# Half 1's row weighing, the low halves of the products and a few searches placed on other engines or at other times

**Trace summary.** How to read it: one execution, slowest core, us unless ns; L and a number is a source line. 1 busy time by engine, 2 the same in 40 slices (tenths; PEclk the granted TensorE clock), 3 DMA queues, 4 the chain that set the end, 5 groups by cost and what they waited for, 6 DMA issues and landing times. The chain is left out here.

```text
span 426.2 us, 7446 instructions
## 1 busy us (share of the span) xinstructions
PE 387.2 (91%) x2323; PEld 226.8 (53%) x2323; DVE 310.9 (73%) x771; ACT 179.7 (42%) x360; POOL 114.9 (27%) x142
## 2 busy tenths in 40 slices
PE   3997599899974999679899998999999999999995
PEld 0675246444453645345455655656556655665663
DVE  2779999999999567998897688566655545555554
ACT  1436877222427445335454453453332233223321
POOL 7702704566621604336344541000000000000000
PEclk9997599999996599999999999999999999999999
DMA  7999310373422245425455541203212221222121
GB/s 177 177 248 200 67 40 3 98 219 116 140 85 74 64 158 153 135 86 179 131 171 157 168 149 51 74 2 100 98 53 71 74 68 58 71 74 66 59 73 49
DMA packets 46520, 45.12 MB, mean 106 GB/s; under 512 B 6236, under 2 KB 37916, under 8 KB 46494
## 3 DMA queue, kind: packets, MB, share of 16 engines
q1 hardware_dynamic: 35740, 37.67, 29.1%
q0 software_dynamic: 8832, 5.24, 8.1%
q10 hardware_dynamic: 1922, 1.88, 1.5%
HBM read 42.03 MB, written 4.98 MB: 110 GB/s over the span
## 5 line engine op out<-in xcount | busy, mean ns | idle before, releaser
L1053 PE MATMUL bank<-early,gu 128*128 128x512 f16 x768 | 176.2, 379 | 2.8 <-DVE arena L1672 2.6
L1053 PEld LDWEIGHTS bank<-early,gu 128*128 128x128 f16 (+1 forms) x768 | 74.6, 98 | 82.0 <-issue 4.7
L514 ACT ACTIVATE arena<-arena 128x512 f16<-128x512 f32 (+1 forms) x66 | 41.5, 629 | 145.7 <-DVE arena L1686 145.7
L1077 PE MATMUL bank<-dp,arena 128*128 128x256 f16 (+1 forms) x768 | 94.2, 273 | 6.6 <-DVE arena L1696 6.6
L1077 PEld LDWEIGHTS bank<-dp,arena 128*128 128x128 f16 x768 | 74.6, 98 | 29.5 <-DVE arena L1696 9.5
L1672 DVE TENSOR_TENSOR arena<-arena,bank 128x512 f32<-128x512 f32 (+1 forms) x66 | 45.1, 684 | 42.9 <-PE bank L1053 34.3
L1696 DVE TENSOR_TENSOR arena<-arena 128x512 f16<-128x512 f32 (+1 forms) x66 | 46.8, 710 | 33.9 <-ACT arena L514 33.9
L425 POOL TENSOR_TENSOR gu<-stage,gu 128x512 f16<-128x512 f32 x32 | 39.1, 1222 | 73.8 <-ACT dp L514 73.8
L947 PE MATMUL bank<-gu,arena 128*128 128x512 f16 x256 | 57.7, 380 | 0.5 <-ACT arena L514 0.5
L1686 DVE TENSOR_TENSOR arena<-arena,early 128x512 f32<-128x512 f32 x64 | 48.8, 762 | 9.3 <-DVE arena L1672 3.6
L729 ACT ACTIVATE arena<-bank 128x512 f32<-128x512 f32 (+1 forms) x66 | 38.6, 587 | 15.4 <-PE bank L1053 15.4
(11 more groups left out here) (194 smaller groups left out, 349.8 us busy)
## 6 DMA issues: line engine op xcount, KB each, us to landing
early<-token_weights SPq DMA_DIRECT2D x126, 128.0 KB, 2.9
stage<-in_gu_t SPq DMA_DIRECT2D x32, 256.0 KB, 2.7
gu<-in_masks_t POOLq DMA_DIRECT2D x16, 256.0 KB, 23.2
stage<-in_dp_t SPq DMA_DIRECT2D x32, 128.0 KB, 2.8
dp<-gu SPq DMA_DIRECT2D x15, 128.0 KB, 2.3
routed_rows<-arena SPq DMA_DIRECT2D x1, 1536.0 KB, 17.8
arena<-routed_rows ACTq DMA_DIRECT2D x4, 384.0 KB, 5.1
expert_rows<-arena SPq DMA_DIRECT2D x6, 256.0 KB, 2.1
```

Of the source, the lines that this page charges most:

```text
L514: return nc.scalar.activation(dst, src, ACT.Copy, scale=scale)
L1053: last = mm(dst[0:m, :], w, x16[:, h, b, c, :], start=(k == 0), stop=(k == 3 * C - 1))
L1077: last = mm(dst, inter16[0:m, s, a, k * P:(k + 1) * P], w, start=(q is None and j == 0 and k % 2 == 0), stop=True, skip_group_check=True)
```

**Old kernel.**

| what | us |
| --- | --- |
| median of 3 runs (range) | 428.79 (428.5 to 429.07) |
| the profiled execution, and its span in the trace | 427.94, 426.2 |
| TensorE busy (share of the span) | 387.2 (91%) |
| VectorE busy | 310.9 (73%) |
| ScalarE busy | 179.7 (42%) |
| GpSimd busy | 114.9 (27%) |

**Reference program.**

```
x = x + tanh(gx0) * softmax(layernorm(sim0(norm(x), ctx)))       # per row of 256
x = x + tanh(gf0) * top1_w * (norm(x) @ (ternary(weight) * scale * mask[top1 expert]))   # 32 experts, top 1
x = x + tanh(gx1) * ((1-g) * norm(x) + g * (A + A^T) / 2)        # A: sigmoid of the 76 largest of each row of sim1(ctx)
x = x + tanh(gf1) * (sum over 64 experts of W * down(silu(gate(x)) * up(x)) + shared expert)  # top 8 of 64
```

**Change tried.**

1. **Loop over half 0, low halves of the products.** `low_step(n)` for n < 33 goes from VectorE to GpSimd, with the wait of `down(n)` on it and a wait of `weigh_step(n)` on the low step of n-2. Half 1's stay on VectorE under a semaphore of their own (`ilo1_ready`).
2. **Half 1's rows.** The weight of each row is applied by ScalarE (`weigh_rows`, two tiles in step 2 and two in step 3); GpSimd multiplies by the scale and adds to X tile by tile in steps 2 to 5 (`add_rows`); VectorE takes the moments of one tile in each of steps 5 to 8 (`rows_stats`, then `rows_ask`). Before, VectorE did all of it, four tiles at a time, in steps 4, 5 and 6.
3. **Pair weights.** `high_half` and `low_half` of pair n+4 are made in step n from step 6 on, where high_half of pair n+8 was made from step 2 on; `load_pair` moves with them. `low_half` of a step stands behind `low_step` on GpSimd.
4. **End of the dense part.** The eight searches there (`find(3)`, two gaps in `dense_rows(14, 2)`, `find(3)`) are gone; the loop has four searches in steps 2 to 4 and from 9 on, three in 5 to 8. ScalarE's and GpSimd's work on pairs 6 and 7 stands behind that on the dense rows.
5. **Dense part, start.** The first instruction of `dense_rows(0)` to `(2)` is done by ScalarE (`started`).
6. **Front.** The load of b_k is SP's first instead of ACT's third; TensorE makes `similar(0)` and `similar(1)` ahead of `router_mean` and `sim1(0, 1)`; VectorE has `find(8)` ahead of `similarity(0)`, the routers' centring behind it, and `find(4)` for `find(3)` ahead of `attend(0)`.

```diff
 # SP
+            sp.dma_start(wk_sb[DC:DC + 1, :], b_k.rearrange("(a d) -> a d", a=1)).then_inc(attn_in, 16)
...
-                if n < PAIRS - 10:
-                    load_pair(10 + n)
+                if 4 <= n < PAIRS - 6:
+                    load_pair(6 + n)
...
             def add_rows(t):
-                pool.wait_ge(part_added, 2 * t + 2)
+                if t < HT:
+                    pool.wait_ge(part_added, 2 * t + 2)
+                else:
+                    pool.wait_ge(zw_ready, t - HT + 1)
                 m = steps(nc.gpsimd.tensor_tensor(Z[:, t, :], Z[:, t, :], scale_sb[:, :], ALU.mult))
                 steps.need(m)
                 nc.gpsimd.tensor_tensor(X[:, t, :], X[:, t, :], Z[:, t, :], ALU.add).then_inc(rows_added, 1)
+            def low_step(n, s, m=P):
+                pool.wait_ge(inter_ready, n + 1)
+                pool.wait_ge(ihi_ready, n + 1)
+                nc.gpsimd.tensor_tensor(inter16[0:m, s, 1, :], inter[0:m, s, :], inter16[0:m, s, 0, :], ALU.subtract
+                                        ).then_inc(ilo_ready, 1)
...
             gather()
-            for q in range(10, PAIRS):
-                low_half(q)
-                if q == 16:
+            low_step(0, 1, I1)
+            low_step(1, 0)
+            for n in range(2, NS):
+                low_step(n, (n + 1) % 2)
+                if n == 8:
                     rsqrt(6, HT)
-            rsqrt(7, HT)
+                if n < 2 + HT:
+                    add_rows(n + 2)
+                elif n + 4 < PAIRS:
+                    low_half(n + 4)
+                if n == 24:
+                    rsqrt(7, HT)
...
+            def started(i):
+                act.wait_ge(dense_ready, i + 1)
+                act.wait_ge(members_ready, 1)
+                copy(Z[:, i, :], ps_dense[i][:, 0:D], c_mem[:, i, 0:1]).then_inc(first_part, 1)
...
+            def weigh_rows(*tiles):
+                for t in tiles:
+                    act.wait_ge(y_in[t - HT], 16)
+                    copy(Z[:, t, :], Z[:, t, :], wtop[:, t:t + 1]).then_inc(zw_ready, 1)
...
                 high_step(n, s)
-                if n + 8 < PAIRS:
-                    high_half(n + 8)
+                if 2 + HT <= n < PAIRS - 4:
+                    high_half(n + 4)
+                if n == 2:
+                    weigh_rows(HT, HT + 1)
+                if n == 3:
+                    weigh_rows(HT + 2, HT + 3)
...
-                if n == 10:
+                if n == 12:
                     mix_rows(1)
...
+            similar(0)
+            similar(1)
             router_mean()
-            similar(0)
             sim1(0, 1)
-            similar(1)
...
-            find(3)
-            dense_rows(DENSE - 2, 2)
+            dense_rows(DENSE - 2)
+            dense_rows(DENSE - 1)
             rows_stats(2)
-            find(3)
-            dense_rows(DENSE - 1)
-            rows_scale(0, HT - 1)
+            rows_scale(HT - 1)
...
             weigh_step(0, 1, I1, first=True)
-            low_step(0, 1, I1)
             weigh_step(1, 0, first=True)
-            low_step(1, 0)
...
                 gate_up(n, s)
-                find(2)
-                if n == 4:
-                    rows_scale(1, *tiles_of(1))
-                if n == 5:
-                    rows_add(*tiles_of(1))
-                if n == 6:
-                    rows_moments(1)
-                if n == 9:
+                find(4 if n in (2, 3, 4) or n > 8 else 3)
+                if 5 <= n < 5 + HT:
+                    rows_stats(n - 1)
+                if n == 8:
+                    rows_ask(1)
+                if n == 11:
                     rows_affine(1)
...
-                    rows_mix(1)
+                    rows_mix(1, HT, HT + 1)
                 if n == 24:
+                    rows_mix(1, HT + 2, HT + 3)
                     rows_moments(1)
...
-                low_step(n, s)
-                find(2)
```

More of the change, by code:

```diff
@@ L494, in _ @@
                 add_parts(t, 0)
-                if t == 2:
-                    low_half(6)
-                    low_half(7)
                 add_parts(t, 1)
                 add_rows(t)
+            low_half(6)
+            low_half(7)
             rsqrt(4, HT)
@@ L675, in _ @@
             grouped(2)
+            started(0)
             grouped(3)
+            started(1)
             high_half(2)
-            high_half(3)
+            started(2)
             router_rows(1)
@@ L681, in _ @@
             router_exp(1)
+            high_half(3)
             sim1_rows(1, 0, 1)
@@ L1067, in down @@
             def down(n, s, q, m=P):
-                pe.wait_ge(ilo_ready, n + 1)
+                if isinstance(n, int) and n < NS:
+                    pe.wait_ge(ilo_ready, n + 1)
+                else:
+                    pe.wait_ge(ilo1_ready, n + (1 - NS))
                 for k in range(HT):
@@ L1390, in dense_rows @@
                 dve.wait_ge(dense_ready, i + 1)
-                steps.need(members_mark[0])
+                dve.wait_ge(members_ready, 1)
                 if bp:
                     dve.wait_ge(dense_free, max(OWN.index(j) + 1 for j in range(i) if ORDER[j][1] == k))
-                if bp == 0:
+                m = 0
+                if i < STARTED:
+                    dve.wait_ge(first_part, i + 1)
+                elif bp == 0:
                     m = steps(v.tensor_scalar(sums, src[:, 0:D], c_mem[:, k, 0:1], None, ALU.mult))
@@ L1462, in rows_sym, with rows_scale @@
                                 ps_sym[h][k][:, :], ALU.add).then_inc(sym_added, 1)
-            def rows_scale(h, *tiles):
-                if h == 0:
-                    dve.wait_ge(late_in, 16 * 4)
-                for t in tiles:
-                    if h == 0:
-                        dve.wait_ge(dense_free, len(OWN))
-                        rows_mark[0] = steps(v.tensor_tensor(Z[:, t, :], Z[:, t, :], scale_sb[:, :], ALU.mult))
-                    else:
-                        dve.wait_ge(y_in[t - HT], 16)
-                        rows_mark[0] = steps(v.scalar_tensor_tensor(Z[:, t, :], Z[:, t, :], wtop[:, t:t + 1],
-                                                                    scale_sb[:, :], ALU.mult, ALU.mult))
+            def rows_scale(t):
+                dve.wait_ge(late_in, 16 * 4)
+                dve.wait_ge(dense_free, len(OWN))
+                rows_mark[0] = steps(v.tensor_tensor(Z[:, t, :], Z[:, t, :], scale_sb[:, :], ALU.mult))
             def rows_add(*tiles):
@@ L1485, in rows_stats @@
             def rows_stats(t):
-                dve.wait_ge(rows_added, t + 1)
+                dve.wait_ge(rows_added, t + 1 if t < HT else t)
                 m = steps(moments(X[:, t, :], t))
@@ L1490, in rows_stats, with rows_ask @@
                 rows_mark[0] = steps(v.bn_aggr(mv[:, t, :], bn[:, t, :]))
+            def rows_ask(h):
+                rows_mark[1] = asked[0]
+                asked[0] += 1
+                steps.need(rows_mark[0])
+                v.tensor_scalar(var_in[:, rows_mark[1], :], mv[:, HT * h:HT * h + HT, 1], 1.0, EPS, ALU.mult, ALU.add
+                                ).then_inc(var_ready, 1)
             def rows_var(t):
@@ L1511, in rows_affine, with rows_mix @@
                 v.tensor_scalar(mix[:, 1, :], mix[:, 0, :], 1.0, None, ALU.add).then_inc(mix_ready, 1)
-            def rows_mix(h):
+            def rows_mix(h, *tiles):
                 dve.wait_ge(sym_added, 2 * h + 2)
-                for t in tiles_of(h):
+                for t in tiles or tiles_of(h):
                     dve.wait_ge(mixed, t + 1)
@@ L1586, in _ @@
             mask_weights(0)
[L1587 to L1590 removed]
+            find(8)
             dve.wait_ge(norm_in, 16 * 2)
@@ L1685, in weigh_step @@
                     dve.wait_ge(ihi_ready, n - 1)
+                    if isinstance(n, int) and n < NS + 2:
+                        dve.wait_ge(ilo_ready, n - 1)
                 v.tensor_tensor(inter[0:m, s, :], gated[0:m, s, :], row, ALU.mult).then_inc(inter_ready, 1)
```

26 lines of the change are left out of this document (12 added, 14 removed).

**After the run.** The kernel now needs 3.3% less time.

| what | before | after |
| --- | --- | --- |
| median of 4 runs each (range), us | 428.64 (427.66 to 429.07) | 414.51 (411.69 to 416.25) |
| profiled execution, its span, us | 427.94, 426.2 | 411.69, 410.0 |
| TensorE, VectorE, GpSimd busy, us | 387.2, 310.9, 114.9 | 381.3, 289.2, 164.1 |

The ratio is 0.9667 (95%: 0.9609 to 0.9726), so the change saves 3.3%. The profiled execution is the fastest of the four. These four runs of the changed kernel lie within 1.1%, four more (experiment 1) within 0.5%; the kernel before lies within 0.3% here and within 0.4 to 0.8% in the runs taken beside the experiments. So a stage is compared here by its length in several traces and not by one time. The ratio of each experiment is to runs of the kernel before taken beside it (medians 427.2 to 427.5).

The account below looks back on a forecast made before the run. VectorE was taken to bound the loop over half 0 (4.12 us of work in a step of 3.89) and the dense part's end. Savings 3.2 + (9.6 - 0.6) = 12.2 gave 415.7 from 427.94, 416.6 as median; range 412 to 421.

Parts of the forecast that it names:

- Dense end: End of the dense part: VectorE loses its searches there, everything behind moves by 3.2 us, bounds 2.5 to 3.7.
- the clock stays up: Rival: TensorE's clock does not fall at the end of the dense part, 2.6 us more gained, 414.0 us; chance 0.12.
- Loop: Loop over half 0: TensorE's waits fall from 9.6 us to 0.6, the rest left for `mix_rows(1)`; bounds 0 to 6.
- 4.12 us in a step of 3.89: Loop over half 0: gate, weigh, low half and four searches on VectorE take 4.12 us against TensorE's step of 3.89.
- the 9.6: TensorE's waits in the loop over half 0: 6.2 low half, 2.6 gate, 0.8 ScalarE's copies of half 1's rows.
- The port: Rival: in half 0's loop GpSimd's instructions hold up VectorE's weighings, 2.6 us of waits for 0.6, 418.6 us; chance 0.14.
- my bound of 1.2: Sign of being wrong: VectorE's weighings in the loop over half 0 lengthen beyond 1.2 us; 0.7 to 1.1 expected.
- GpSimd's step: Loop over half 0: with a pair's low half GpSimd has 3.0 us in a step of 3.89, with 4.1 to spare.
- the last rival: GpSimd becomes the bound of half 0's loop at 4.8 us a step, 15.9 us of cost, 432.5 us; chance 0.05.
- the 0.8 of this wait: TensorE's wait in half 0's loop for ScalarE's copies of half 1's rows, counted among the waits that go.
- ScalarE's round: Rival: half 0's gate waits and copies' wait come from ScalarE's queue, so 3.4 us stay, 420.0 us; chance 0.14.
- Front: Front and start of the dense part: no gain forecast, bounds 0.6 us gained and 0.5 lost.

Follow-up runs that it names:

- experiment 1: The changed kernel run again twice without an edit: 415.18 us (ratio 0.9727) in 4 runs, and 416.59 us in one run.
- first repeat: Trace from the first rerun of the changed kernel without an edit; the median of that rerun's 4 runs is 415.18 us.
- experiment 6: The changed kernel with the eight searches put back at the end of the dense part: median 417.83 us, ratio 0.9733.
- Experiment 11: Changed kernel with ScalarE's transposed rows of half 1 ahead of high step 27 and 12 unused matmuls ahead of the last dense experts: 410.30 us, ratio 0.9602.
- experiment 4: The kernel before with only half 0's low halves of the products moved from VectorE to GpSimd: 426.61 us, ratio 0.9973.
- experiment 2: The changed kernel with half 0's low halves of the products back on VectorE: 418.51 us, ratio 0.9794.
- experiment 3: The changed kernel with half 1's rows back on VectorE in steps 4 to 6, low halves still on GpSimd: median 417.40 us, ratio 0.9742.
- experiment 5: The changed kernel with half 1's rows back on VectorE and the pairs' weights loaded and split from step 2 on: 416.51 us, ratio 0.9738.
- experiment 8: The changed kernel with each low half of half 0's products taken twice by GpSimd: 433.85 us, ratio 1.0170.
- experiment 9: The changed kernel with ScalarE's transposed rows of half 1 moved ahead of the high step of expert 27: 411.69 us, ratio 0.9644.

**Why the prediction was right, and where it was not.**

The traces add up as follows (us, changed minus before): start of the routed matmuls, from there to the first pair, the loop, logits to half 1's first project, the rest.

| | front, dense | dense end | loop | logits | rest | sum |
| --- | --- | --- | --- | --- | --- | --- |
| predicted | 0 | -3.2 | -9.0 | 0 | 0 | -12.2 |
| profiled execution | -1.1 | -5.9 | -9.3 | 0 | 0 | -16.3 |
| first repeat | -0.2 | -4.4 | -10.0 | +1.7 | 0 | -13.1 |

- **Dense end.** Right: 3.3 on VectorE, and experiment 6 undoes it with 3.4. The clock is the part that I counted at nothing. It fell, as forecast, but came back sooner. From the start of the matmuls behind the stand to the first pair TensorE takes 13.8 and 15.2 (profiled execution, first repeat) for 15.9, so that 0.7 to 2.1 us more were gained, which I put down to the clock without a run that shows it alone. The rival "the clock stays up" had 2.6. Another 0.4 stands ahead: the four `adjacency` take 2.97 for 3.38. Experiment 11 shows that no more is to be had from the clock: with it up throughout, VectorE's expert weights end last.
- **Loop: the sum right, partly by luck, and the cause only in part.** The waits on VectorE are gone, and 9.3 to 10.0 stand for 9.0. The step that failed is the reading of these waits as the average of 4.12 us in a step of 3.89. That sum holds only where four searches stand; behind 225 us, where no search is left before the change, VectorE is busy for 34.5 of 47 us. By experiment 4 the move of the low half alone gives 1.5 of loop length, and by experiment 2 nothing waits in steps 4 to 7 with the low halves on VectorE. In these steps, where 5.5 of the 9.6 lay, what makes TensorE wait is lumps of two-input operations stretched by GpSimd's splits beside them. That is shown with the low halves on GpSimd (3 against 5); for the kernel before it is inferred from its stretched lumps. The change takes this away in two ways. Splits that begin at step 6 are enough (experiment 3); whether pieces on other engines would be enough beside early splits was not tried, since experiment 2 has both. The low halves matter for the later waits and add 4.0 to 4.7 of length once the lumps are gone. The waits around the mix stand in every kernel of the table but the changed one; which of its parts ends them was not tried alone.
- **What a wait costs.** I took the loop's gain as the sum of the waits. Of the 9.6 only 7.3 to 8.0 went, since the wait at the logits grew. But less its waits the loop is 112.8 before and 110.8 in all three traces of the changed kernel, so 2.0 us were gained that stand in no wait. Most of it stands in the steps that wait. The step below, from one project to the next, takes 174.02 - 168.52 = 5.50, which is 0.39 more than an ordinary step of 3.90 and its wait of 1.21 together; in the other steps with a wait it is 0.15 to 0.40. That this made up for the logits is luck.

```profile
168.52 2.75 PE L1053 MATMUL bank<-early,gu 128*128 128x512 f16 x12
172.48 1.49 PE L1077 MATMUL bank<-dp,arena 128*128 128x256 f16 x12 [1.21 <-DVE arena L1696]
174.02 2.75 PE L1053 MATMUL bank<-early,gu 128*128 128x512 f16 x12
```

- **The port.** I priced it on weighings, and there it costs little: 0.76 to 0.83 in the mean. One of 1.74 in the profiled execution lies over my bound of 1.2; in the repeats none is over 1.05. What I had wrong is where I looked: it had already cost VectorE in the kernel before, in the lumps (2.57 and 2.38, for 1.67 and 2.01 in experiment 3), and after the change it costs GpSimd (dp's low half 1.00 for 0.68).
- **GpSimd's step.** Mis-sized: 3.0 forecast, 3.4 measured; no wait for the low half appeared, and the margin is 0.5 us a step. The price of the last rival was wrong as well. By its sum a step of 4.46 costs 22 x 0.57 - 4.1 = 8.4 us, and the kernel is slower than before only from 4.63 on. In experiment 8 the step is 4.46, the loop is 18.4 longer and the time is 1.7% above that of the kernel before.
- **Half 1's logits.** I let the 0.8 of this wait go with the others. It grew to 1.5 to 2.3, because it hangs on ScalarE's queue and not on VectorE. "ScalarE's round" named ScalarE for this wait and was right there; for the gate's waits it was wrong. The clock's fall behind the wait costs 1.7 to 2.1 in two of three traces.
- **Front.** Mis-sized: 0 forecast within 0.6, 1.3 measured in the median of the traces. It moved by more than the 0.6 that I had named as a sign of being wrong. The first matmul is 0.6 sooner; which of the moved instructions gives the rest stays open.

The errors at the front, at the clock and at the logits partly cancel. That too is luck, and it is why the median came out 2.1 us below the forecast and no more.

**What to carry to other kernels.**

An engine's average load in a loop did not tell what the others waited for: look first at the steps in which the waits stand, and at the length of the same instruction there and elsewhere. Where VectorE has several two-input operations in a row, look what GpSimd does beside them, and move either in time before moving work to another engine. And when a chain of waits goes, look at the next queue that is late; here it was the order of a few copies on ScalarE, worth 1.5 to 2.3 us of wait, and in two of three traces a fall of the clock behind it.

**What the runs showed of the hardware.**

- The same VectorE work (four scalings of 128x256) took 1.67, 2.57, 2.99 and 3.89 us (experiment 3, before, experiments 5 and 4). The longer ones stood beside two or three GpSimd instructions, of which those of 128x512 took 1.34 to 1.50 for 1.16.
- TensorE's granted clock differs between executions of one kernel: after the wait at half 1's logits it fell in two of three traces. Over all kernels it fell there in seven of the nine traces with a wait of 1.4 us or more. Without this wait (experiments 4, 5, 9 and 11) no trace shows a low clock there, and in one execution of experiment 11 the whole span from 50 to 407 us ran at 2.4 GHz. This is a part of the scatter and not all of it: without the wait, the runs of experiments 9 and 11 still lie 0.8% and 1.0% apart.
